# Band mask of the first attention's transposed scores: a VectorE minimum on the exponentials in place of TensorE products with the identity

## What was changed

The constant bandT (0 where kept, -1e30 where not) becomes keepT (3e38 where kept, 0 where not). TensorE no longer adds the mask to the score banks: one matmul of 256 columns with the identity goes for each of the 8 banks of a sequence, and the bf16 mask tile with it. VectorE takes instead, once for each of the four groups, the minimum of the exponentials of the band half (4 heads x 128 queries, f32) and keepT, in place in PT1. The four operations stand at four places of VectorE's program, and the matmuls with V1 wait for them.

```diff
@@ -68,7 +68,7 @@
 
 CONST_COLS = {}
 _at = 0
-for _name, _n in (("ident", 128), ("band", 128), ("causal", 128), ("bandT", 128),
+for _name, _n in (("ident", 128), ("band", 128), ("causal", 128), ("keepT", 128),
                   ("pick1", H1), ("pick3", H3)):
     CONST_COLS[_name] = (_at, _at + _n)
     _at += _n
@@ -109,7 +109,7 @@
         identb = sb("identb", [P, P], BF16)
 
 
-        MASKS = {"mask_q0": ("causal",) * 4, "mask_k0": ("bandT",) * 2}
+        MASKS = {"mask_q0": ("causal",) * 4}
         masks = {n: sb(n, [P, P * len(MASKS[n])], BF16) for n in MASKS}
 
         mask_last = CST[:, CONST_COLS["band"][0]:CONST_COLS["causal"][1]]
@@ -196,8 +196,8 @@
             sem(n) for n in ("x1_ready", "x2_ready", "z2_ready", "out_ready"))
         qk3_ready, exp3 = sem("qk3_ready"), sem("exp3")
 
-        low1, y3_ready, select1, x1b_ready = (
-            sem(n) for n in ("low1", "y3_ready", "select1", "x1b_ready"))
+        low1, y3_ready, select1, x1b_ready, band1 = (
+            sem(n) for n in ("low1", "y3_ready", "select1", "x1b_ready", "band1"))
         rstd_ready = {i: sem(f"rstd_ready{i}") for i in (0, 1, 3)}
 
         evac1, max1, msplit1, mcopy1, norm1, ln1 = (
@@ -777,6 +777,16 @@
                 nc.vector.scalar_tensor_tensor(out=bias2[:], in0=nmaxr2[:], scalar=1.0 / 16.0, in1=row2_16[:],
                                                op0=ALU.mult, op1=ALU.add).then_inc(max2, 1)
 
+            def keep_band(t, g):
+
+                a = t - LAG["A"]
+                if not on("A", t):
+                    return
+                dve.wait_ge(exp1, N_T1 * a + 3 * g + 2)
+                p = PT1[:, g, 0:2, :].rearrange("p f (u w q) -> p (f u) w q", u=2, w=2)[:, :, 1, :]
+                nc.vector.tensor_tensor(p, p, cst("keepT").unsqueeze(1).broadcast_to([P, 4, P]), ALU.min)\
+                    .then_inc(band1, 1)
+
             def run(t, odd):
                 wait_weights(dve, t)
                 if fixed(t) and t == 1:
@@ -844,16 +854,21 @@
                     norm_moments_twice(1, ln2, N_LN2 * b + 2)
                 if on("C1", t) and draining(t):
                     norm_XN(c1)
+                keep_band(t, 0)
                 if on("C", t):
                     divide3(c)
+                keep_band(t, 1)
                 if on("C1", t) and not draining(t):
                     norm_XN(c1)
+                keep_band(t, 2)
                 if on("C", t):
                     dve.wait_ge(attn3, c + 1)
                     dve.wait_ge(y3_ready, c + 1)
                     for r0, r1, tile, f0, f1 in NESTED_OUT:
                         nc.vector.tensor_tensor(Y3[r0:r1, tile, f0:f1], bank_of("C4")[r0:r1, tile * D + f0:tile * D + f1],
                                                 Y3[r0:r1, tile, f0:f1], ALU.add).then_inc(ln3, 1)
+                keep_band(t, 3)
+                if on("C", t):
                     dve.wait_ge(ln3, N_LN3 * c + 4)
                     norm(3, Y3, ln3, N_LN3 * c, 4)
                 if on("A", t):
@@ -1104,11 +1119,7 @@
                 if f < 2:
                     for u in range(2):
                         h = 4 * g + 2 * f + u
-                        mm(bank[:, u * S:u * S + S], k1[:, h, 0:P], q1[:, h, :], start=(u == 0), stop=False,
-                           skip_group_check=True)
-                    last = mm(bank.rearrange("p (u w q) -> p u w q", u=2, w=2)[:, :, 1, :], identb[:],
-                              masks["mask_k0"][:].rearrange("p (u q) -> p u q", u=2), start=False, stop=True,
-                              skip_group_check=True)
+                        last = mm(bank[:, u * S:u * S + S], k1[:, h, 0:P], q1[:, h, :], start=True, stop=True)
                 else:
                     for u in range(4):
                         h = 4 * g + u
@@ -1131,6 +1142,7 @@
 
                     pe.wait_ge(norm3, 8 * (t - LAG["C"]) + (6 if g == 0 else 8))
                 pe.wait_ge(select1, N_SEL1 * a + 2 * g + 1)
+                pe.wait_ge(band1, 4 * a + g + 1)
                 for u in range(4):
                     mm(bank[32 * u:32 * u + 32, :], v1[:, 0, 4 * g + u, :],
                        p[:, u // 2, (u % 2) * S:(u % 2) * S + S], start=even, stop=False,
@@ -1213,7 +1225,7 @@
                     for projection in (Pq, Pk, Pv):
                         for i in range(4):
                             projection(i, first=True)
-                    pe.wait_ge(const_ready, 11)
+                    pe.wait_ge(const_ready, 9)
                     pe.wait_ge(pool_ready, 8)
                 wait_weights(pe, t)
 
@@ -1358,7 +1370,7 @@
     put("ident", np.eye(P))
     put("causal", causal)
     put("band", band)
-    put("bandT", band.T)
+    put("keepT", np.where(band.T == 0.0, 3.0e38, 0.0))
     for name, heads in (("pick1", H1), ("pick3", H3)):
         pick = np.zeros((32, heads))
         for h in range(heads):
```

## The program it belongs to

```python
q_pos = jnp.arange(C)[:, None] * W + jnp.arange(W)[None, :]
kt_pos = jnp.arange(C)[:, None] * W - W + jnp.arange(2 * W)[None, :]
mg = jnp.arange(P)[None, None, :] <= q_pos[:, :, None]          # prefix of 16 keys
diff = q_pos[:, :, None] - kt_pos[:, None, :]
mt = (diff >= 0) & (diff < W) & (kt_pos[:, None, :] >= P)       # window of 128 keys
scores = jnp.concatenate([jnp.where(mg[None, None], sg, neg), jnp.where(mt[None, None], st, neg)], axis=-1)
attn = jax.nn.softmax(scores, axis=-1)
out = jnp.einsum('bhcqk,bhckd->bhcqd', attn, vcat)
...
x = _layernorm(x + _L0_attn_ref(x, L0_attn_w_qkv, L0_attn_w_out), axis=-1)
```

## Where the time went without the edit

| what | value |
|---|---|
| time, median of 3 | 685.12 us |
| profiled execution: its own time, its span | 685.32 us, 683.6 us |
| TensorE matmuls busy | 647.6 us, 95% |
| VectorE busy | 500.3 us, 73% |
| ScalarE busy | 348.1 us, 51% |
| GpSimd busy | 275.4 us, 40% |
| mean granted TensorE clock | 0.984 |
| chain that ended last | TensorE 76%, VectorE 11%, issue 5% |

### Its profile

How to read it: one execution, slowest core, us unless ns; L and a number is a source line. 1 busy time by engine, 2 the same in 40 slices (tenths; PEclk the granted TensorE clock), 3 DMA queues, 4 the chain that set the end, 5 groups by cost and what they waited for, 6 DMA issues and landing times.

```text
span 683.6 us, 17921 instructions
## 1 busy us (share of the span) xinstructions
PE 647.6 (95%) x6141; PEld 462.9 (68%) x6141; DVE 500.3 (73%) x1820; ACT 348.1 (51%) x788; POOL 275.4 (40%) x492
## 2 busy tenths in 40 slices
PE   7899899999999999999999999999999999979785
PEld 5446577777767777677776777677777677757553
DVE  4647587888778787878868787777878787866462
ACT  2134636565554647455563656456464746526431
POOL 3132635444334535434343534334453543424311
PEclk9789999999999999999999999999999999999998
DMA  8851616153341616134151605225161524300000
GB/s 261 229 165 38 195 40 186 40 168 81 93 142 46 184 54 185 39 111 135 50 174 46 192 31 169 78 66 169 49 177 55 154 72 134 100 16 3 16 16 16
DMA packets 46893, 71.38 MB, mean 104 GB/s; under 512 B 3760, under 2 KB 39280, under 8 KB 43760
## 3 DMA queue, kind: packets, MB, share of 16 engines
q1 hardware_dynamic: 46832, 70.67, 35.0%
HBM read 41.30 MB, written 29.36 MB: 103 GB/s over the span
## 4 chain that ended last, share of the span: by engine, by line
PE 76%; DVE 11%; issue 5%; ACT 3%; DMA 2%; POOL 2%; SPq 0%; DVEq 0%; ACTq 0%; POOLq 0%
PE acc L875 8%; PE misc L881 7%; PE misc L875 7%; PE col_ps L1107 4%; PE acc L1135 4%; PE acc L1082 4%; PE row_ps L942 4%; PE misc L1159 3%; PE row_ps L875 2%; PE col_ps L1055 2%; PE row_ps L964 2%; PE misc L889 2%; PE row_ps L1115 2%; PE misc L1013 2%; PE acc L1140 2%
## 5 line engine op out<-in xcount | busy, mean ns | idle before, releaser
L437 POOL TENSOR_TENSOR rstd<-vare,minus_half 128x2 f32<-128x2 f32 (+1 forms) x48 | 38.7, 807 | 187.8 <-DVE nmean L647 147.8
L430 POOL TENSOR_TENSOR parts<-rest,parts 128x512 bf16<-128x512 f32 x32 | 38.0, 1192 | 154.2 <-ACT parts L494 154.2
L720 DVE CUSTOM_DVE_ANT_0 unused<-row_ps,CST 128x256 f32<-128x256 f32 x256 | 92.8, 420 | 8.1 <-issue 7.8
L588 ACT ACTIVATE PT<-col_ps 128x512 f32<-128x512 f32 x128 | 69.8, 601 | 24.6 <-PE col_ps L1109 24.6
L422 POOL TENSOR_SCALAR_AFFINE_SELECT PT<-PT 128x512 f32<-128x512 f32 x128 | 82.0, 641 | 0.0
L875 PE MATMUL acc<-XT,W 128*128 128x256 f32 x256 | 73.2, 395 | 0.1
L753 DVE RECIPROCAL rsum<-acc 128x128 f32<-128x128 f32 (+1 forms) x64 | 36.8, 615 | 31.3 <-PE acc L1082 31.2
L710 DVE TENSOR_REDUCE nmax<-row_ps 128x4 f32<-128x512 f32 x64 | 43.4, 680 | 20.7 <-PE row_ps L937 20.2
L942 PE MATMUL row_ps<-K,Q 96*128 96x256 bf16 x256 | 51.0, 282 | 1.5 <-DVE nmax L720 0.9
L875 PEld LDWEIGHTS acc<-XT,W 128*128 128x128 f32 x256 | 43.4, 191 | 13.3 <-issue 8.6
L588 ACT ACTIVATE PT<-row_ps 128x512 f32<-128x512 f32 x64 | 38.1, 595 | 23.7 <-PE row_ps L1115 23.7
(11 more groups left out here) (167 smaller groups left out, 1721.3 us busy)
## 6 DMA issues: line engine op xcount, KB each, us to landing
stacks_dram<-parts SPq DMA_DIRECT2D x32, 384.0 KB, 4.0
Q<-stacks_dram SPq DMA_DIRECT2D x16, 768.0 KB, 5.7
K<-stacks_dram SPq DMA_DIRECT2D x16, 768.0 KB, 5.6
stacks_dram<-parts SPq DMA_DIRECT2D x32, 256.0 KB, 3.8
XT<-in_xT SPq DMA_DIRECT2D x16, 256.0 KB, 5.6
stacks_dram<-parts SPq DMA_DIRECT2D x32, 128.0 KB, 4.1
XR<-in_x SPq DMA_DIRECT2D x16, 256.0 KB, 2.8
CT<-in_ctxT SPq DMA_DIRECT2D x16, 256.0 KB, 5.5
```

What stands on the lines that cost most here:

```text
L430: nc.gpsimd.tensor_tensor(parts[:, i, 2, :, :].rearrange("p m t -> p (m t)"), rest[:, i, :], parts[:, i, 1, :, :].rearrange("p m t -> p (m ...
L437: nc.gpsimd.tensor_tensor(rstd[:, i:i + norms, :], vare[:, i:i + norms, :], minus_half[:, 0:2 * norms].rearrange("p (n q) -> p n q", q=2), ...
L588: nc.scalar.activation(PT1[:, j // 3, j % 3, :], BANKS[COL_BANKS1[j % 3]], ACT.Exp, scale=0.25).then_inc(exp1, 1)
L720: last = nc.vector.tensor_tensor_reduce(unused[:, h, :], row_ps[:, (j + 1) % 2, u * S:u * S + S], mask_last[:], -1.0, 3.0e38, ALU.add, ALU ...
```

## Expected

TensorE was taken as full, but arriving 0.88 us early and waiting for VectorE's divide1: +2.5 at loop turns, +1.6 at other boundaries, -1.8 in two first attentions, together +2.3, rounded to +1.4: 686.5 us, 8 in 10 between 678 and 691.

## Measured

New time over old: 1.0216, so slower.

The changed kernel takes 699.91 us, the median of 4 runs from 699.19 to 701.97, against 685.79 us for the kernel before in the same session: a ratio of 1.0216, 95% interval 1.0178 to 1.0254. It is slower by about 14 us.

The account below looks back on a forecast made before the run.

Parts of the forecast that it names:

- The step that failed: Before the add of Y3: TensorE has its product ready 0.88 us sooner, while the add starts at the earliest about 0.15 us sooner.
- the second and third minimum: On VectorE before the add of Y3: together 1.3 us, using up nearly all of a 1.47 us gap.
- What the removal is worth: On TensorE: 8 mask matmuls a sequence removed, 0.88 us a step, 14 us over 16 sequences if nothing else ended later.
- The price of one mask matmul: On TensorE: each mask matmul takes 0.11 us on the chain.
- VectorE's tail: Last layer norm through divide1: ends about 0.5 us later; adds 0.5 us at five loop turns, 0.2 at eight other boundaries.
- the fourth minimum: On VectorE: has no gap to fit in, so layer norm and divide1 end about 0.5 us later.
- The first two sequences: First attentions without a third beside them: VectorE idle, so each keeps its 0.88 us gain, -1.8 us together.
- The price of a minimum: On VectorE: 0.65 us each, four a step, so 2.6 us a step; possibly quicker than the PSUM row.

## Afterwards

### Why the prediction was wrong

The forecast was 686.5 us, between 678 and 691; the kernel took 699.9.

Below, A3 are the transposed scores of the first attention, A4 is its output product and C4 that of the third attention; a step runs from A3 through C4 to A4 and on to the next A3. Of 14.8 us that the profiled execution grew, 9.7 lie between A3 and A4 of the 14 steps that have a third attention beside the first, 3.4 in the first two sequences, which have none, and 1.7 between A4 and the next A3.

**Main cause: a PSUM bank that was not traced.** C4 writes the same bank of misc as the transpose of the normalised input (Z). VectorE frees the bank when it reads Z into XN, and two of the four new minima stand in VectorE's program ahead of that read. The first of them fell into an idle gap; the second moved the end of the read from 6.25 to 6.90 us after A3's first matmul, where C4 had started at 6.44. TensorE waited there 14 times, 9.9 us in all, and before the change not once. With the product moved to the other bank, and nothing else, the changed kernel took 689.9 us instead of 699.9; with only the read of Z moved ahead of the second minimum it took 693.1 (the kernel before took 684.3 beside these two and 685.8 beside the changed kernel); the same bank change in the kernel before moved nothing (ratio 0.999, 0.997 to 1.001). So the wait for the bank is shown to carry 9 to 10 of the 14 us by the first of these runs and 5 to 7 by the second, in which C4 still starts close behind the read of Z (6.43 us in, against its end at 6.29).

**The step that failed** is the one that let the third attention's product come sooner. In the forecast's words: "although TensorE now has its product ready 0.88 us sooner". The forecast placed the second and third minimum in VectorE's idle time before the add of Y3 (the third attention's product and its residual), and took the end of that idle time, C4's product, as something that could only come sooner. But that product itself depends on VectorE's work ahead of the gap. Counted from the first matmul of the transposed scores, the add of Y3 started 8.40 us in (349.62 to 358.02), where before the change it was 7.73 (342.25 to 349.98). Even with masks and minima both left out, C4 started only 0.33 us sooner than before (6.11 us in against 6.44), 0.07 us behind the read of Z. Idle time that ends with another engine's result is free only if that result doesn't hang on one's own earlier operations.

**What the removal is worth was over-priced.** The price of one mask matmul, 0.11 us on the chain, was right. That eight of them give 0.88 us a step was the second error: with the masks simply left out, minima and all, the kernel took 680.9 us against 684.3 (ratio 0.9947, 0.9920 to 0.9975), and a steady step won 0.26 us between A3 and A4. TensorE looked full there, but it kept pace with ScalarE: the scores of one group wait until the exponentials of the group before have emptied the bank, and Z waits for ScalarE too. A TensorE at 95% with no gap said that it was busy, not that it was the limit. The mask matmuls had filled time that otherwise is waiting.

**VectorE's tail was forecast rightly in kind and lay hidden.** The forecast had the fourth minimum push layer norm and divide1 0.5 us later, and every step get 0.2 to 0.5 us longer by it. In the changed kernel C4's wait holds back both engines, so that little of it shows (A4 to the next A3 grew by 1.7 us in 15 steps). With C4 in the other bank it comes out: divide1 ends 14.55 us after the first score matmul (344.75 to 359.30) where it was 14.19 (342.25 to 356.44), and the stretch from A4 to the next A3 is 6.0 us longer in 15 steps, 0.4 us each. As A4 comes 0.26 us sooner there, a whole step is 0.1 us longer inside the loop's body and some 0.3 at its turns. The tail, and the first two sequences, is what keeps even the repaired kernel 0.7% behind.

**The first two sequences were to give 0.88 us each.** They cost 0.9 and 2.6 us. In the first it is GpSimd's selects that set the end: TensorE waited for them four times, 1.6 us in all. The small operation that GpSimd runs ahead of each select took up to 0.70 us beside a minimum, where it mostly takes 0.19 without one, so that the last select ended 9.54 us after A3's first matmul, and 7.94 us with no minima. Two of these small operations and the select between them, after:

```profile
42.49 0.62 POOL L417 TENSOR_TENSOR pool_fence<-minus_half 128x1 f32<-128x1 f32 x1
43.07 0.63 POOL L422 TENSOR_SCALAR_AFFINE_SELECT PT<-PT 128x512 f32<-128x512 f32 x1
43.67 0.62 POOL L417 TENSOR_TENSOR pool_fence<-minus_half 128x1 f32<-128x1 f32 x1
```

The whole of this sequence from A3 to A4 took 9.10 us before, 9.95 after and 8.35 with no minima. So where VectorE is idle the minima cost 1.6 us by way of GpSimd, which the forecast put at nothing. In the second sequence (A3 from 70.5 us before, 71.2 us after) TensorE's products with V1 waited 1.78 us for GpSimd's select, against 1.08 us, and from about 75 to 82 us the granted clock was down. Busy time of each engine in two stretches, with TensorE's granted clock in the third column from the right, before:

```profile
70.50:74.00 3.50, 3.27 (x26) 1.86 (x26) 2.30 (x11) 2.98 (x7) 1.91 (x2) 1.00 0.52 135
74.00:81.00 7.00, 5.90 (x76) 3.85 (x74) 2.99 (x8) 4.28 (x9) 6.43 (x18) 1.00 0.98 302
```

and after:

```profile
70.90:74.50 3.60, 2.70 (x20) 1.30 (x20) 3.42 (x14) 2.91 (x7) 2.01 (x2) 1.00 0.56 167
74.90:81.70 6.80, 5.33 (x47) 3.05 (x48) 2.38 (x7) 3.48 (x7) 5.67 (x16) 0.53 0.94 292
```

A group of eight products took 1.08 us there against 0.64 at full clock. With no minima the same sequence was 1.3 us longer than before, with a shorter stretch at the low clock. How much of the 2.6 us is clock and how much is waiting was not tried apart.

**The price of a minimum** was put at 0.65 us and is 0.73 us in the mean, 0.69 in the mean of the 23 that overlap no select of GpSimd. That is 0.3 us a step.

### What to carry to other kernels

Before work is put ahead of an operation in an engine's fixed order, list what that operation releases: not only the result that it makes, but the PSUM bank that it frees, and who writes there next. An idle gap of an engine is a place for new work only if what ends the gap doesn't hang on that engine's own operations ahead of it. And matmuls that are taken out of a stretch which another engine paces give back only what the slowest partner leaves: leave the work out first, as one run, to learn the most that the exchange can bring.

### What the runs showed of the hardware

GpSimd's selects are slowed by VectorE's minima, though no semaphore ties them. In the changed kernel 87 selects that overlap no minimum take 0.63 us each in the mean, and 41 that overlap one 1.04 us. The GpSimd timeline after, in the step whose C4 starts at 356.66 us:

```profile
354.85 1.09 POOL L422 TENSOR_SCALAR_AFFINE_SELECT PT<-PT 128x512 f32<-128x512 f32 x1
...
356.05 1.57 POOL L422 TENSOR_SCALAR_AFFINE_SELECT PT<-PT 128x512 f32<-128x512 f32 x1
...
357.73 0.63 POOL L422 TENSOR_SCALAR_AFFINE_SELECT PT<-PT 128x512 f32<-128x512 f32 x1
```

The first two run beside the minima at 354.75 and 356.45 us, the third beside none. The Trainium skill, page "SBUF — State Buffer", section "SBUF: two separate sides", states that VectorE and GpSimd share a port pair of SBUF, which a VectorE operation with two SBUF inputs and a GpSimd operation that reads SBUF hold exclusively, one blocking the other. The trace agrees in that selects beside a minimum are slower. By the same section the one that starts first holds the ports to its end, and that the trace does not bear out, as far as GpSimd's times can be read: the select of 356.05 us began 0.40 us before the minimum, and yet the minimum took its 0.67 us and the select 1.57, more than its own 0.63 and the minimum's 0.67 together. In the steady steps it cost nothing on the path: with the third attention's product in the other bank, A3 to A4 took 142.94 us for sequences 2 to 12 with the minima, and 142.94 with none. In the first sequence it cost 1.6 us, as told above.

In the second sequence the granted clock was 1.00 before the change and 0.53 for 6.8 us after it. TensorE had been busy 2.70 of 3.60 us ahead of the fall, and 3.27 of 3.50 us in the same place before. That the missing mask matmuls lowered the clock is not shown: with them put back beside the minima it fell in the same sequence too (0.51 from 78 to 80 us), for a shorter stretch, and so it did with masks and minima both left out (0.57 from 74 to 76 us). The Trainium skill, page "TensorE: Matmul & The Clock Gate", section "Part 1: The HAM clock gate (the "warmup" mystery)", says that the low clock is the default and that activity releases it. The trace agrees: the granted clock was close to 1.2 GHz in that stretch, which began while TensorE waited 1.78 us for a select, and 2.4 GHz in the steady steps, where TensorE is nearly always busy.
